# Attention edges of the second graph layer: both sums of a group in one PSUM tile, added by one VectorE instruction, with block numbers read a step ahead

## The chip, the cores and the metric

One NeuronCore of a Trainium2 chip runs the whole program. The metric is the device time of one execution in microseconds (us); lower is better.

## The reference, cut to what matters

Four blocks follow each other on 3125 nodes of width 256, all in fp32: a graph convolution over 50,000 edges, a mixture of 8 experts, an attention layer over the same edges, and a feed-forward block on selected tokens. The change is in the attention layer:

```python
qkv = (h @ W_qkv + b_qkv).reshape(n, 3, H, DH)            # H = 8 heads of DH = 32
q, k, v = (qkv[:, 0], qkv[:, 1], qkv[:, 2])
score = jnp.einsum('ehd,ehd->eh', q[dst], k[src]) * SCALE
ex = jnp.exp(score - segment_max(score, dst)[dst])
denom = segment_sum(ex, dst)
h_new = segment_sum((ex / denom[dst])[:, :, None] * v[src], dst)
```

The edges come sorted by `dst`.

## The kernel before

**Items, groups, chunks.** Nodes are cut into 25 blocks (windows) of 128. An item is 256 edges that are summed into one block. A group is two items (four tiles of 128 edges), and there are 110 groups. The second item of a group goes to the same block as the first or to the next one, never further. `g_row` holds the sum of the two block numbers of each group, so that `both >> 1` is the first block and `(both + 1) >> 1` the second. `item_windows` reads this sum from SBUF into a register of the engine that asks (`value_load`) and works out the two numbers there.

**The stage.** `attention_edges` runs one step for each group. A chunk is four groups; the place of a step in its chunk is 0, 1, 2 or 3. Each engine has its own order of work in a step, written out by hand, and the engines meet only through semaphores. `rounds` writes the first 24 steps out, loops four times over a body of 20 steps, and writes the last ones out. In step r:

- GpSimd gathers the key and value rows of group r + 3 by four indirect DMAs (L1874), once TensorE's sums of group r - 6 are done.
- ScalarE makes the one-hot matrices `hot` of group r + 3 (L1893, L1895) and copies their transpose for group r + 2 from PSUM to `spread` (L1925). At place 1 it also makes the exponentials of the chunk before (L1900, L1912).
- TensorE, in this order: at place 0 the transpose of the scores (L1938), at place 1 `carries` (L1942); the queries of group r + 1, `spread` times the block of `q` (L1949, block numbers read by `item_windows` just ahead); the sums of group r - 6, `hot` times the weighted rows (L1958), one accumulation for each item in its own PSUM tile `a_agg`; at place 0 `tails` (L1963), at place 1 the transpose of the exponentials (L1967); the transpose of `hot` for group r + 2 (L1973); at place 1 `grow` (L1978), which waits for `first` and `diag` of VectorE.
- VectorE, in this order: for each item of group r - 7 one add of PSUM to the running sums (L2009, block numbers read just ahead); the weights on the value rows of group r - 6 (L2015), for which TensorE's sums wait; at place 2 the rescaling of one block (L2021, L2023, with its own read of a block number); queries times keys of group r (L2028); at place 0 the first two scans (L2033 to L2035), at place 1 the second two (L2040 to L2046); the reduction to scores (L2049); at place 0 L2055 to L2057, which wait for `tails`; at place 1 `first` and `diag` (L2061, L2062).

So a chain goes once through each chunk: scores of place 3, L1938, scans, `tails`, L2057, the adds and L2015 and L2028 of place 1, second scans, L2049, L2062, `grow`, and then the queries of place 2.

`need` puts the waits of the next instruction on its engine. These are the adds of before:

```python
wins = item_windows(dve, c, a.n)
for j in range(JG):
    need(dve, s_dg, (s_agg, a.n * JG + j + 1), (s_acc, a.n * JG + j), *([(s_rs, 2 * a.chunk + 2)] if a.place == 0 else []))
    to = window(c.sums, wins[j])
    v.tensor_tensor(to, to, ap[j][:, 0:DM], ALU.add).then_inc(s_acc, 1)
```

Of the kernel before, what the change touches and what calls it, by code (L numbers as in the profile page):

```python
# [23 lines left out]
P = 128  # L24
# [8 lines left out]
CT = 2  # L33
# [298 lines left out]
def item_windows(eng, c, n):  # L332


    both = eng.value_load(c.g_row[0:1, bass.ds(n, 1)], min_val=0, max_val=2 * (NW - 1))
    return both >> 1, (both + 1) >> 1


def window(t, n):
# [1221 lines left out]
def project_qkv(c, A):  # L1561
# [6 lines left out]
    with ExitStack() as s:  # L1568
# [16 lines left out]
        with nc.Block() as block:  # L1585
# [23 lines left out]
            @block.gpsimd  # L1609
            def _(pool):  # L1610
                for t in range(NW):
                    need(pool, s_pg, (s_ab[t % RING], (t // RING + 1) * 16 * TOPK))
                    nc.gpsimd.tensor_tensor(ab[:, t % RING, 0, :], ab[:, t % RING, 0, :], ab[:, t % RING, 1, :], ALU.add).then_inc(s_pr, 1)
                    need(pool, s_pg, (s_pr, t + 1))
                    nc.gpsimd.tensor_tensor(window(c.x, t), window(c.x, t), ab[:, t % RING, 0, :], ALU.add).then_inc(s_x, 1)
                nc.gpsimd.memset(c.sums[:, 0:NW, :], 0.0).then_inc(s_clr, 1)
                pool.wait_ge(s_clr, 1)

            @block.tensor
# [182 lines left out]
class Edges:  # L1802
# [3 lines left out]

    def __init__(self, it, q):
        self.n = it * self.UNROLL + q
        self.slot, self.turn = q % self.RING, it * (self.UNROLL // self.RING) + q // self.RING
        self.pair = q % 2  # L1810
        self.place = q % self.CHUNK
        self.chunk = it * (self.UNROLL // self.CHUNK) + q // self.CHUNK
        self.cslot = (q // self.CHUNK) % 5


def closed(chunk):
# [4 lines left out]
def attention_edges(c, A):  # L1821
# [8 lines left out]
    with ExitStack() as s:  # L1830
# [14 lines left out]
        apart = c.sb("a_apart", [P, IG, P], F32, s)  # L1845
        hot = c.x[:, :, :].rearrange("p t d -> p (t d)")[:, 0:R * IG * P].rearrange("p (s n) -> p s n", n=P)
        qp = [c.ps(f"a_q{p}", [P, IG * D], F32, s) for p in range(2)]
        ap = [c.ps(f"a_agg{p}", [P, 512], F32, s) for p in range(JG)]
        hT = c.ps("a_hotT", [P, IG * P], F32, s)
        misc = c.ps("a_misc", [P, 512], F32, s)  # L1850
        scT, tails, carries, grow, exs = misc[:, 0:P], misc[0:H, 128:128 + 2 * CH], misc[:, 160:196], misc[:, 196:196 + H], misc[:, 256:256 + P]
# [6 lines left out]
        with nc.Block() as block:  # L1858
# [6 lines left out]

            @block.gpsimd
            def _(pool):
                def step(at):
                    g = at(3)
                    if real(g):  # L1870

                        need(pool, c.sem("poolgate"), (s_idx, g.n + 1), (s_agg, (g.n - R + 1) * JG))
                        for j in range(IG):
                            nc.gpsimd.indirect_dma_start(out=rows[:, g.slot * IG + j, 0:2 * D], out_offset=None, in_=c.kv_dram,  # L1874
                                                         in_offset=bass.IndirectOffsetOnAxis(ap=idx[:, g.slot, j:j + 1], axis=0)).then_inc(s_rows[g.slot], 16)
                rounds(pool, step, 4, LAG + 1, Edges)

            @block.scalar
            def _(act):
                act.preload_act_table_set("natural_log_exp_and_others")  # L1880

                def step(at):
                    g = at(4)
                    if real(g):

                        need(act, s_ag, (s_rows[g.slot], g.turn * 64))
                        nc.scalar.copy(idx[:, g.slot, :], c.src_i[:, bass.ds(g.n * IG, IG)]).then_inc(s_idx, 1)
                    g = at(3)
                    if real(g):

                        need(act, s_ag, (s_agg, (g.n - R + 1) * JG), (s_hot, g.n))
                        for j in range(IG):
                            nc.scalar.activation(apart[:, j, :], c.iota_n[:, :], ACT.Abs, bias=c.dst_rel[:, bass.ds(g.n * IG + j, 1)], scale=-1.0).then_inc(s_ap, 1)  # L1893
                        need(act, s_ag, (s_ap, (g.n + 1) * IG))
                        nc.scalar.activation(hot[:, four(g), :], apart[:, :, :], ACT.Relu, bias=1.0, scale=-1.0).then_inc(s_hot, 1)  # L1895
                    i = at(0)
                    if i.place == 1 and closed(i.chunk - 1):
                        ch = i.chunk - 1
                        need(act, s_ag, (s_df, ch + 1), (s_xT, ch))
                        nc.scalar.activation(exT[:, :], diff[:, :], ACT.Exp, scale=SCALE).then_inc(s_exp, 1)  # L1900
                        need(act, s_ag, (s_fl, ch + 1), (s_fi, 2 * ch))
                        nc.scalar.activation(factor[:, :], fall[:, :], ACT.Exp, scale=SCALE).then_inc(s_f, 1)
                        need(act, s_ag, (s_xT, ch + 1))
                        t = 0
                        while t < CH // IG:
                            at_slot = at(t - 1 - CH // IG)
                            k = 1
                            while t + k < CH // IG and at_slot.slot + k < R:
                                k += 1
                            if real(at_slot):  # L1910
                                k = min(k, NIG - at_slot.n) if isinstance(at_slot.n, int) else k
                                last = nc.scalar.copy(rows[:, at_slot.slot * IG:(at_slot.slot + k) * IG, 2 * D:ROW],  # L1912
                                                      exs[:, t * IG * H:(t + k) * IG * H].rearrange("p (t h) -> p t h", h=H))
                            t += k
                        last.then_inc(s_ex, 1)
                    if i.place == 2 and closed(i.chunk):

                        need(act, s_ag, (s_df, i.chunk), (s_cs, 2 * i.chunk))
                        nc.scalar.copy(new[:, :], c.new[:, bass.ds(i.chunk, 1), :].rearrange("p a n -> p (a n)")).then_inc(s_new, 1)
                        nc.scalar.copy(passes[:, :, :], c.passes[:, :, bass.ds(i.chunk, 1), :].rearrange("p w a t -> p w (a t)")).then_inc(s_new, 1)  # L1920
                    h = at(2)
                    if real(h):

                        need(act, s_ag, (s_ht, h.n + 1), (s_q, h.n - 1))
                        nc.scalar.copy(spread[:, h.pair, :, :].rearrange("p a n -> p (a n)"), hT[:, :]).then_inc(s_sp, 1)  # L1925
# [2 lines left out]
            @block.tensor  # L1928
            def _(pe):
                mm, tr = nc.tensor.matmul, nc.tensor.transpose  # L1930

                def step(at):
                    i = at(0)
# [9 lines left out]
                    g = at(1)  # L1943
                    if real(g):

                        wins = item_windows(pe, c, g.n)
                        need(pe, None, (s_sp, g.n + 1), (s_pr, g.n - 1), own=True)
                        for j in range(IG):
                            last = mm(qp[g.pair][:, j * D:(j + 1) * D], spread[:, g.pair, j, :], window(c.q, wins[j // CT]), start=True, stop=True)  # L1949
                        last.then_inc(s_q, 1)  # L1950
                    m = at(-LAG)
                    if real(m):

                        for j in range(JG):
                            need(pe, None, (s_msg, m.n + 1), (s_acc, (m.n - 1) * JG + j + 1), own=True)
                            for half in range(CT):
                                t = m.slot * IG + j * CT + half
                                last = mm(ap[j][:, 0:DM], hot[:, t, :], rows[:, t, D:ROW], start=(half == 0), stop=(half == CT - 1))  # L1958
                            last.then_inc(s_agg, 1)
                    if i.place == 0 and closed(ch):  # L1960

                        need(pe, None, (s_en, ch + 1), own=True)
# [12 lines left out]
                    if i.place == 1 and closed(ch):  # L1975

                        need(pe, None, (s_fi, 2 * ch + 2), (s_ex, ch + 1), own=True)
                        mm(grow, first[:, :], diag[:, :], start=True, stop=True).then_inc(s_gr, 1)  # L1978
                rounds(pe, step, 4, LAG + 1, Edges)

            @block.vector
            def _(dve):
# [2 lines left out]
                flat = lambda t: t.rearrange("p a n -> p (a n)")  # L1985
                back = lambda t: t[:, ::-1]
                own = c.own_tile[:, :].rearrange("p (a t) -> p a t", a=1).broadcast_to([P, 2, CH])

                def linked(ch, n):

# [8 lines left out]
                def step(at):  # L1999
# [2 lines left out]
                    a = at(-LAG - 1)  # L2002
                    if real(a):

                        wins = item_windows(dve, c, a.n)
                        for j in range(JG):
                            need(dve, s_dg, (s_agg, a.n * JG + j + 1), (s_acc, a.n * JG + j), *([(s_rs, 2 * a.chunk + 2)] if a.place == 0 else []))
                            to = window(c.sums, wins[j])
                            v.tensor_tensor(to, to, ap[j][:, 0:DM], ALU.add).then_inc(s_acc, 1)  # L2009
                    m = at(-LAG)  # L2010
                    if real(m):

# [2 lines left out]
                        v.tensor_tensor(by_head(rows[:, four(m), D:2 * D]), by_head(rows[:, four(m), D:2 * D]), ex, ALU.mult).then_inc(s_msg, 1)  # L2015
                    if i.place == 2 and closed(ch):

                        w, _ = item_windows(dve, c, ch * (CH // IG))
                        need(dve, s_dg, (s_gr, ch + 1), (s_acc, (i.n - LAG) * JG))
                        to = c.agg[:, bass.ds(w, 1), 0:D].rearrange("p a (h d) -> p (a h) d", h=H)  # L2020
                        v.scalar_tensor_tensor(to, grow.rearrange("p (h a) -> p h a", a=1).broadcast_to([P, H, DH]), 1.0, to, ALU.add, ALU.mult).then_inc(s_rs, 1)  # L2021
                        to = flat(c.agg[:, bass.ds(w, 1), D:DM])
# [13 lines left out]
                    if i.place == 1 and closed(ch):  # L2036
# [7 lines left out]
                        need(dve, s_dg, (s_exp, ch))  # L2044
                        v.tensor_tensor(diff[:, :], scT, peak[:, :], ALU.subtract).then_inc(s_df, 1)
                        v.tensor_scalar(fall[:, :], c.carried[:, 0, 0:1], peak[0:H, 0:1], 0.0, ALU.subtract, ALU.min).then_inc(s_fl, 1)  # L2046
                    if real(i):
                        need(dve, s_dg, (s_pr, i.n + 1))
                        v.tensor_reduce(sc[:, i.cslot, i.place * IG:(i.place + 1) * IG, :].rearrange("p t h -> p (t h)"),  # L2049
# [357 lines left out]
```

## Time and profile before

| | |
|---|---|
| median of 3 runs | 2358.1 us (2356.45 to 2360.24) |
| profiled execution, first to last instruction | 2476.2 us, mean granted TensorE clock 0.890 |
| PE busy, share of the span | 1900.7 us, 77% |
| DVE busy | 1635.6 us, 66% |
| ACT busy | 1065.9 us, 43% |
| POOL busy | 1127.1 us, 46% |
| sums of the attention edges (L1958), first to last | 1433.5 to 2164.1 us |

The profiled execution is known only by its span; no other time is given for it. It is 118 us longer than the median of the runs. PE is TensorE's matmuls, PEld its weight loads, DVE VectorE, ACT ScalarE, POOL GpSimd; a name with a q at its end is that engine's sequencer. Shares of busy time are averages over stages with different limits, so they don't say what one stage waits for.

### The profile page before, as it was taken

The page shows a single profiled execution, that of the slowest core. Times are in us where ns is not written, and L with a number is a line of the kernel's source. Part 1 is how long each engine was busy: PE and PEld are TensorE (multiplying, and loading weights), DVE is VectorE, ACT ScalarE, POOL GpSimd, SP SyncE. Part 2 cuts the span into 40 slices and gives each one's busy share as a digit, 9 for nine tenths or more (in the row PEclk, how much of TensorE's full clock was granted, in tenths as well). Part 3 has the DMA queues.
Part 4 walks back from the last instruction along what each step waited for, and adds up shares of the span by engine and source line. Part 5 has one row for each costly group of instructions (what it writes and reads, how often), then busy time and mean ns, then how long its engine had stood idle before and what let it go on. Part 6 is the DMA issues. An engine that isn't in the chain of part 4 may idle for free. (4 is left out here: it accounts for less than half of the span.)

```text
span 2476.2 us, 44345 instructions
## 1 busy us (share of the span) xinstructions
PE 1900.7 (77%) x10786; PEld 1621.3 (65%) x10787; DVE 1635.6 (66%) x3035; ACT 1065.9 (43%) x2312; POOL 1127.1 (46%) x1154
## 2 busy tenths in 40 slices
PE   4589899899998989549838477777777777651798
PEld 3478788788887878439827356555655556431698
DVE  4367677677776745425448277778778777687465
ACT  2567677576676635214301344334344343010343
POOL 0455555555554502444434566666667666030200
PEclk8799999999999989569959789999999998785799
DMA  3333233233332212133325555555555555010100
GB/s 98 119 92 99 85 95 97 83 96 92 89 98 84 83 43 83 41 127 121 96 82 191 172 142 153 158 162 153 154 152 166 150 160 153 17 54 2 37 21 32
DMA packets 124320, 255.92 MB, mean 103 GB/s; under 512 B 23428, under 2 KB 68885, under 8 KB 124182
## 3 DMA queue, kind: packets, MB, share of 16 engines
q0 software_dynamic: 61792, 186.60, 26.2%
q1 hardware_dynamic: 61974, 66.65, 8.9%
q10 hardware_dynamic: 416, 1.18, 0.1%
q8 instruction: 43, 0.70, 0.1%
q14 instruction: 95, 0.78, 0.1%
HBM read 221.93 MB, written 34.24 MB: 103 GB/s over the span
## 5 line engine op out<-in xcount | busy, mean ns | idle before, releaser
L1874 POOL DMA_INDIRECT a_rows<-kv_table,a_idx x440 | 474.2, 1078 | 291.1 <-issue 150.6
L317 POOL DMA_INDIRECT e_rows<-h_table,e_idx x440 | 430.3, 978 | 348.9 <-ACT e_idx L324 228.9
L1949 PE MATMUL a_q<-q,a_spread 128*128 x880 | 260.5, 447 | 106.2 <-ACT a_spread L1925 54.9
L1949 PEld LDWEIGHTS a_q<-q,a_spread 128*128 128x128 f32 x880 | 182.8, 218 | 150.3 <-issue 124.4
L695 DVE TENSOR_TENSOR e_msg<-e_w,e_rows 128x1024 f32<-128x1024 f32 x110 | 134.8, 1225 | 197.0 <-PE e_w L614 163.5
L1958 PE MATMUL a_agg<-a_rows,x 128*128 128x264 f32 x880 | 239.7, 420 | 23.4 <-DVE a_rows L2015 15.1
L610 PE MATMUL e_w<-w2h,e_hidl 128*128 128x256 f32 x880 | 251.7, 308 | 0.4 <-DVE e_msg L695 0.4
L582 PE MATMUL e_agg<-e_msg,e_hot 128*128 128x256 f32 x880 | 240.3, 396 | 0.0
L611 PE MATMUL e_w<-w2l,e_hidh 128*128 128x256 f32 x880 | 231.0, 284 | 0.0
L1958 PEld LDWEIGHTS a_agg<-a_rows,x 128*128 128x128 f32 x880 | 180.6, 210 | 71.6 <-issue 21.4
L630 ACT COPY sums<-e_agg x220 | 81.9, 372 | 264.9 <-PE e_agg L582 185.2
L1925 ACT COPY a_spread<-a_hotT 128x512 f32<-128x512 f32 x110 | 64.4, 585 | 300.9 <-PE a_hotT L1973 184.4
L614 PE MATMUL e_w<-w2h,e_hidh 128*128 128x256 f32 x880 | 177.0, 283 | 0.0
L610 PEld LDWEIGHTS e_w<-w2h,e_hidl 128*128 128x128 f32 x880 | 169.9, 193 | 4.2 <-issue 1.1
L611 PEld LDWEIGHTS e_w<-w2l,e_hidh 128*128 128x128 f32 x880 | 169.8, 193 | 3.1
L582 PEld LDWEIGHTS e_agg<-e_msg,e_hot 128*128 128x128 f32 x880 | 151.8, 191 | 16.2
L2009 DVE TENSOR_TENSOR sums<-sums,a_agg 128x264 f32 x220 | 94.3, 429 | 100.5 <-issue 54.0
L2028 DVE TENSOR_TENSOR a_rows<-a_q,a_rows 128x1024 f32<-128x1024 f32 x110 | 133.9, 1217 | 37.1 <-remote 18.4
L1893 ACT ACTIVATE a_apart<-iota_n,dst_rel 128x128 f32<-128x128 f32 x440 | 140.5, 392 | 0.6 <-issue 0.5
L2049 DVE TENSOR_REDUCE a_sc<-a_rows 128x32 f32<-128x1024 f32 x110 | 133.6, 1215 | 8.2 <-issue 0.2
L665 DVE TENSOR_TENSOR e_hidl<-e_hid,e_hidh 128x1024 fp32r<-128x1024 f32 x110 | 136.0, 1236 | 3.4
L682 DVE SCALAR_TENSOR_TENSOR e_hid<-e_soft,e_z 128x1024 f32<-128x1024 f32 x110 | 133.6, 1214 | 6.4 <-ACT e_soft L650 6.4
(419 smaller groups left out, 4605.9 us busy)
## 6 DMA issues: line engine op xcount, KB each, us to landing
e_ea<-in_eaT SPq DMA_DIRECT2D x220, 64.0 KB
m_rows<-expert_rows SPq DMA_DIRECT2D x32, 272.0 KB
e_rows<-h_table,e_idx POOLq DMA_INDIRECT x440
a_rows<-kv_table,a_idx POOLq DMA_INDIRECT x440
q_ab<-expert_out SPq DMA_DIRECT2D x50, 128.0 KB, 3.4
kv_table<-q_kv SPq DMA_DIRECT2D x25, 256.0 KB, 2.0
u_stage<-in_m_w SPq DMA_DIRECT2D x16, 256.0 KB
x<-in_x SPq DMA_DIRECT2D x1, 3200.0 KB, 13.4
```

The source lines that it names most:

```text
L317: c.nc.gpsimd.indirect_dma_start(out=rows[:, g.slot8, j, :], out_offset=None, in_=table, in_offset=bass.IndirectOffsetOnAxis(ap=idx[:, g.s ...
L582: last = mm(bank(wins[j]), hot[:, g.slot4, t, :], msg[:, g.slot4, t, :], start=False, stop=False, skip_group_check=True)
L610: mm(w, hidl[:, g.slot, cols[k]], w2h[:, k, :], start=(k == 0), stop=False)
L611: mm(w, hidh[:, g.slot4, cols[k]], w2l[:, k, :], start=False, stop=False)
L614: last = mm(w, hidh[:, g.slot4, cols[k]], w2h[:, k, :], start=False, stop=(k == KC - 1))
L665: low = lambda to, x, h: v.tensor_tensor(to, x, h.bitcast(F32), ALU.subtract)
L695: v.tensor_tensor(msg[:, g.slot4, :, :], wp[:, :].rearrange("p (a d) -> p a d", a=IG), rows[:, g.slot8, :, :], ALU.mult).then_inc(s_msg, 1)
L1874: nc.gpsimd.indirect_dma_start(out=rows[:, g.slot * IG + j, 0:2 * D], out_offset=None, in_=c.kv_dram, in_offset=bass.IndirectOffsetOnAxis( ...
L1893: nc.scalar.activation(apart[:, j, :], c.iota_n[:, :], ACT.Abs, bias=c.dst_rel[:, bass.ds(g.n * IG + j, 1)], scale=-1.0).then_inc(s_ap, 1)
L1949: last = mm(qp[g.pair][:, j * D:(j + 1) * D], spread[:, g.pair, j, :], window(c.q, wins[j // CT]), start=True, stop=True)
L1958: last = mm(ap[j][:, 0:DM], hot[:, t, :], rows[:, t, D:ROW], start=(half == 0), stop=(half == CT - 1))
L2028: v.tensor_tensor(keys, qp[i.pair][:, :].rearrange("p (a d) -> p a d", a=IG), keys, ALU.mult).then_inc(s_pr, 1)
```

## The change

In `attention_edges`:

- The two PSUM tiles of the sums become one tile of two neighbouring banks. A group's first item is summed into bank 0. The second goes into bank `moved`, 0 or 1, which is the parity of the group's number in `g_row`, that is the distance of its two blocks; the bank comes from a register of TensorE. So that bank 1 holds zeros where nothing is moved, a matmul of a zero tile `none` (fp32r, 264 columns) starts bank 1 in every group.
- VectorE adds both banks, 528 columns, to the two blocks from `both >> 1` on in one instruction. It waits for both items' sums. The semaphores `s_agg` and `s_acc` count groups and no longer items.
- `Ahead` reads block numbers a step ahead and keeps them in registers. TensorE reads both its numbers (queries and sums) of the next step between its queries and its sums. VectorE reads the number of its adds between the scans and L2049 of the step before, and the block number of place 2's rescaling at the same spot of place 1. Where the step that would have read ahead is in another part of the program (the first step of the loop's body, and the first after it) the number is read at its use.
- GpSimd clears one block more of the sums, and the zero tile once.

```diff
-                nc.gpsimd.memset(c.sums[:, 0:NW, :], 0.0).then_inc(s_clr, 1)
+                nc.gpsimd.memset(c.sums[:, :, :], 0.0).then_inc(s_clr, 1)
...
+class Ahead:
+    def __init__(self, load):
+        self.load, self.kept = load, {}
+    def take(self, step, name, n):
+        value = self.kept.pop((step, name), None)
+        return self.load(n) if value is None else value
+    def fetch(self, step, name, n):
+        self.kept[(step, name)] = self.load(n)
...
-        ap = [c.ps(f"a_agg{p}", [P, 512], F32, s) for p in range(JG)]
+        ap = c.ps("a_agg", [P, JG, 512], F32, s)
+        none = c.sb("a_none", [P, DM], F32R, s)
...
+                nc.gpsimd.memset(none[:, :].bitcast(F32), 0.0).then_inc(s_none, 1)
...
@@ in the TensorE block
-                        wins = item_windows(pe, c, g.n)
+                        both = ahead.take(i.step, "q", g.n)
+                        wins = both >> 1, (both + 1) >> 1
...
                     if real(m):
+                        moved = ahead.take(i.step, "sums", m.n) & 1
+                    if real(at(2)):
+                        ahead.fetch(i.then, "q", at(2).n)
+                    if real(at(1 - LAG)):
+                        ahead.fetch(i.then, "sums", at(1 - LAG).n)
+                    if real(m):
+                        need(pe, None, (s_msg, m.n + 1), (s_acc, m.n), own=True)
+                        mm(ap[:, 1, 0:DM], none[:, 0:P], none[:, 0:DM], start=True, stop=False, skip_group_check=True)
                         for j in range(JG):
-                            need(pe, None, (s_msg, m.n + 1), (s_acc, (m.n - 1) * JG + j + 1), own=True)
+                            to = ap[:, 0, 0:DM] if j == 0 else ap[:, bass.ds(moved, 1), 0:DM].rearrange("p a d -> p (a d)")
                             for half in range(CT):
                                 t = m.slot * IG + j * CT + half
-                                last = mm(ap[j][:, 0:DM], hot[:, t, :], rows[:, t, D:ROW], start=(half == 0), stop=(half == CT - 1))
-                            last.then_inc(s_agg, 1)
+                                last = mm(to, hot[:, t, :], rows[:, t, D:ROW], start=(j == 0 and half == 0), stop=False, skip_group_check=True)
+                        last.then_inc(s_agg, 1)
...
@@ in the VectorE block
-                        wins = item_windows(dve, c, a.n)
-                        for j in range(JG):
-                            need(dve, s_dg, (s_agg, a.n * JG + j + 1), (s_acc, a.n * JG + j), *([(s_rs, 2 * a.chunk + 2)] if a.place == 0 else []))
-                            to = window(c.sums, wins[j])
-                            v.tensor_tensor(to, to, ap[j][:, 0:DM], ALU.add).then_inc(s_acc, 1)
+                        w = ahead.take(i.step, "sums", a.n)
+                        need(dve, s_dg, (s_agg, a.n + 1), (s_acc, a.n), *([(s_rs, 2 * a.chunk + 2)] if a.place == 0 else []))
+                        to = c.sums[:, bass.ds(w, JG), :]
+                        v.tensor_tensor(to, to, ap[:, :, 0:DM], ALU.add).then_inc(s_acc, 1)
...
-                        w, _ = item_windows(dve, c, ch * (CH // IG))
+                        w = ahead.take(i.step, "crossing", ch * (CH // IG))
...
+                    if real(at(-LAG)):
+                        ahead.fetch(i.then, "sums", at(-LAG).n)
+                    if i.place == 1 and closed(ch):
+                        ahead.fetch(i.then, "crossing", ch * (CH // IG))
                     if real(i):
                         need(dve, s_dg, (s_pr, i.n + 1))
                         v.tensor_reduce(sc[:, i.cslot, i.place * IG:(i.place + 1) * IG, :].rearrange("p t h -> p (t h)"),
                                        rows[:, four(i), 0:D].rearrange("p t (h d) -> p t h d", h=H), AX.X, ALU.add).then_inc(s_sc, 1)
```

## Rows read from the trace of the kernel before

**Rows 1.** The page: its first line.

```profile
span 2476.2 us, 44345 instructions
```

**Rows 2.** One line's instructions, L1942: two matmuls in each chunk.

```profile
L1942 PE MATMUL a_misc<-carried,heads_of_row x56: 272/293/423, 1420.9 to 2147.3; 8*128 8x34 f32 x56
```

**Rows 3.** Timeline, places 3 and 0: start us, duration us, engine, line; idle before.

```profile
1700.71 1.99 PE L1949 MATMUL a_q<-q,a_spread 128*128 x8 [0.62 <-ACT a_spread L1925]
...
1705.88 1.99 PE L1949 MATMUL a_q<-q,a_spread 128*128 x8 [0.92 <-issue]
...
1709.14 1.22 DVE L2049 TENSOR_REDUCE a_sc<-a_rows 128x32 f32<-128x1024 f32 x1
...
1710.49 0.32 PE L1938 MATMUL a_misc<-ident,a_sc 128*128 128x128 f32 x1
...
1711.54 1.99 PE L1949 MATMUL a_q<-q,a_spread 128*128 x8 [0.72 <-issue]
...
1714.74 0.19 DVE L2035 TENSOR_TENSOR a_ends<-a_peak,own_tile 128x32 f32<-128x32 f32 x1
1714.88 1.22 DVE L2049 TENSOR_REDUCE a_sc<-a_rows 128x32 f32<-128x1024 f32 x1
...
1715.24 0.23 PE L1963 MATMUL a_misc<-a_ends,rows_of_head 128*8 128x32 f32 x2
...
1717.12 0.14 DVE L2055 COPY carried<-carried 8x1 f32<-8x1 f32 x1 [1.02 <-DMA expert_out<-m_ys,m_to]
```

**Rows 4.** Timeline of the same chunk, place 1 and the queries of place 2.

```profile
1717.58 0.15 DVE L2057 TENSOR_TENSOR_SCAN carried<-a_passes,a_misc 8x16 f32<-8x16 f32 x1
...
1718.56 0.43 DVE L2009 TENSOR_TENSOR sums<-sums,a_agg 128x264 f32 x1 [0.83 <-issue]
...
1719.63 1.22 DVE L2015 TENSOR_TENSOR a_rows<-a_rows 128x1024 f32<-128x1024 f32 x1
...
1723.94 0.29 DVE L2045 TENSOR_TENSOR a_diff<-a_misc,a_peak 128x128 f32<-128x128 f32 x1 [0.26 <-DVE a_peak L2043]
...
1724.27 1.20 DVE L2049 TENSOR_REDUCE a_sc<-a_rows 128x32 f32<-128x1024 f32 x1
...
1725.59 0.21 DVE L2062 SCALAR_TENSOR_TENSOR a_diag<-ident,a_factor 8x8 f32<-8x8 f32 x1
...
1725.85 0.38 PE L1978 MATMUL a_misc<-a_diag,a_first 8*128 8x8 f32 x2 [0.28 <-DVE a_diag L2062]
...
1726.84 2.43 PEld L1949 LDWEIGHTS a_q<-q,a_spread 128*128 128x128 f32 x8 [0.70 <-issue]
```

**Rows 5.** Instructions of L335 (`item_windows`) on VectorE's sequencer: durations ns min/median/max.

```profile
L335 DVEq FUSED_REGOPS  x234: 46/190/197, 1429.4 to 2159.7; - x117
...
L335 DVEq TENSOR_LOAD <-g_row x138: 300/310/325, 1429.1 to 2159.4; - x138
...
L335 DVEq SEQ_ASSERT  x138: 23/23/33, 1429.7 to 2160.0; - x138
```

**Rows 6.** Instructions of L335 from 1702.5 to 1703.0 us, TensorE's sequencer.

```profile
L335 PEldq TENSOR_LOAD <-g_row x1: 308/308/308, 1702.9 to 1702.9; - x1
```

**Rows 7.** Windows: length; busy PE, PEld, DVE, ACT, POOL; granted clock; DMA share, GB/s.

```profile
1726.80:1733.70 6.90, 5.93 (x21) 4.68 (x21) 5.63 (x9) 2.51 (x9) 2.79 (x3) 0.75 0.42 114
```

**Rows 8.** Windows of one chunk each, from one L1942 to the next.

```profile
1744.10:1773.40 29.30, 21.34 (x89) 16.75 (x89) 21.23 (x36) 11.60 (x37) 17.61 (x17) 0.88 0.56 158
...
1880.90:1905.70 24.80, 18.99 (x89) 14.45 (x89) 20.91 (x36) 10.99 (x36) 18.76 (x17) 1.00 0.61 170
```

**Rows 9.** Groups by line: VectorE adds from PSUM of 256 and 512 columns.

```profile
L1689 DVE TENSOR_TENSOR q_kv<-q_p,q_b 128x512 f32<-128x512 f32 x25 | 17.0, 680 | 0.0
...
L1688 DVE TENSOR_TENSOR q<-q_p,q_b 128x256 f32<-128x256 f32 x25 | 10.6, 422 | 15.5 <-issue 14.1 <-PE q_p L1639 1.4
```

**Rows 10.** Timeline of the projection before: fp32r matmuls of 256 columns in a row.

```profile
1357.96 0.28 PE L1636 MATMUL q_p<-q_wh,q_xTl 128*128 128x256 f32 x1
...
1358.08 0.28 PE L1637 MATMUL q_p<-q_wl,q_xTh 128*128 128x256 f32 x1
```

More of the change, by code:

```diff
@@ L336, in item_windows, with item_pair @@
     return both >> 1, (both + 1) >> 1
+def item_pair(eng, c, n):
+    return eng.value_load(c.g_row[0:1, bass.ds(n, 1)], min_val=0, max_val=2 * (NW - 1))
 def window(t, n):
@@ L1808, in __init__ @@
         self.n = it * self.UNROLL + q
+        self.step = self.n if isinstance(self.n, int) else ("loop", q)
+        self.then = self.n + 1 if isinstance(self.n, int) else ("loop", q + 1)
         self.slot, self.turn = q % self.RING, it * (self.UNROLL // self.RING) + q // self.RING
@@ L1847, in attention_edges @@
         qp = [c.ps(f"a_q{p}", [P, IG * D], F32, s) for p in range(2)]
-        ap = [c.ps(f"a_agg{p}", [P, 512], F32, s) for p in range(JG)]
+        ap = c.ps("a_agg", [P, JG, 512], F32, s)
+        none = c.sb("a_none", [P, DM], F32R, s)
+        s_none = c.sem("a_none")
         hT = c.ps("a_hotT", [P, IG * P], F32, s)
@@ L1870, in step @@
                     if real(g):
-                        need(pool, c.sem("poolgate"), (s_idx, g.n + 1), (s_agg, (g.n - R + 1) * JG))
+                        need(pool, c.sem("poolgate"), (s_idx, g.n + 1), (s_agg, g.n - R + 1))
                         for j in range(IG):
@@ L1889, in step @@
                     if real(g):
-                        need(act, s_ag, (s_agg, (g.n - R + 1) * JG), (s_hot, g.n))
+                        need(act, s_ag, (s_agg, g.n - R + 1), (s_hot, g.n))
                         for j in range(IG):
@@ L1930, in _ @@
                 mm, tr = nc.tensor.matmul, nc.tensor.transpose
+                ahead = Ahead(lambda n: item_pair(pe, c, n))
                 def step(at):
@@ L1978, in step @@
                         mm(grow, first[:, :], diag[:, :], start=True, stop=True).then_inc(s_gr, 1)
+                pe.wait_ge(s_none, 1)
                 rounds(pe, step, 4, LAG + 1, Edges)
@@ L1987, in _ @@
                 own = c.own_tile[:, :].rearrange("p (a t) -> p a t", a=1).broadcast_to([P, 2, CH])
+                ahead = Ahead(lambda n: item_pair(dve, c, n) >> 1)
                 def linked(ch, n):
@@ L2016, in step @@
                     if i.place == 2 and closed(ch):
-                        w, _ = item_windows(dve, c, ch * (CH // IG))
-                        need(dve, s_dg, (s_gr, ch + 1), (s_acc, (i.n - LAG) * JG))
+                        w = ahead.take(i.step, "crossing", ch * (CH // IG))
+                        need(dve, s_dg, (s_gr, ch + 1), (s_acc, i.n - LAG))
                         to = c.agg[:, bass.ds(w, 1), 0:D].rearrange("p a (h d) -> p (a h) d", h=H)
```

## The prediction

> **What bounds the kernel now.** I read the page first, for the span [rows 1], then the windows and the timeline of the attention edges, because busy shares over the whole program don't say what this stage waits for. The stage repeats by chunks of four groups. L1942 runs twice a chunk, so its 56 instructions from 1420.9 to 2147.3 us are 28 chunks, 26.9 us apart on the mean [rows 2]. That makes about 27 periods; a tenth of a microsecond in each is 2.7 us, 0.11% of the 2476.2 us span [rows 1]. The profiled span is 118 us above the median of the runs; I carry the difference worked out in the span over to the median unscaled.
>
> Next I followed one chunk in the timeline, asking at each instruction what it waited for. It falls into two parts.
>
> *From the queries of place 2 to L2055.* TensorE is nearly the limit. Queries start at 1700.71, 1705.88 and 1711.54 [rows 3]: 5.17 us apart, then 5.66. The 5.17 is TensorE's own round (queries, sums, transpose, then ScalarE's copy, then queries). The 5.66 is VectorE's doing: L1938 at 1710.49 waits for the scores, whose reduction ends at 1710.36, and behind it TensorE reads its block number, so that its queries come 1.05 us after L1938 [rows 3]. Later, L2049 of place 0 ends at 1716.10 but L2055 starts only at 1717.12, waiting for `tails`, which TensorE started at 1715.24 [rows 3]. I have no cause for that delay. Where the delay is this long, it hides whatever VectorE does just before.
>
> *From L2055 to the queries of the next place 2.* Here VectorE is the limit and TensorE waits. L2057 ends at 1717.73, the first add starts 0.83 later, L2015 starts 1.07 after the add, then the scans run in a chain to L2045 and L2049; L2062 ends at 1725.80, L1978 starts at 1725.85, and the queries 0.99 after that [rows 4]. In this part a block number's read is plainly visible: on VectorE it is a load of 0.31 us, register work of up to 0.19 and 0.05, and an assertion of 0.02 [rows 5], 0.57 together, and the engine has nothing else to do during it.
>
> **The change, part by part.**
>
> *One add in place of two, place 1.* The stretch from the end of L2057 to L2015 is 1.90 us: 0.83 idle, two adds of 0.43 with 0.29 between them, less an overlap of 0.08 with L2015 (1.07 in all) [rows 4]. The merged add has 264 columns more. PSUM adds of 256 and 512 columns take 422 and 680 ns [rows 9], 1.01 ns a column, so it takes 0.43 + 0.27 = 0.70 us, and L2015 starts 0.62 after it. The idle time loses the read's 0.57, leaving 0.26. So 1.90 becomes 0.88: 1.02 off. Bounds: the width costs nothing (1.3 off) or the full second add of 0.43 (0.86 off).
>
> *The reads move in front of L2049.* At places 2 and 3, L2049 waits for the 1.2 us multiplication L2028 anyway, and a read of 0.57 fits inside. At places 0 and 1 that multiplication is long over and scans lie between, so L2049 follows them at once today: at place 1 it starts 0.33 after L2045 starts [rows 4]. The changed kernel issues two reads there, that of the next adds and that of the rescaling. The second costs nothing today, since it runs under L2015. Two reads are 1.14 us; they can start when L2046 has been issued, right behind L2045, and the waits and issue of L2049 come after them. I put L2049 at 1.4 instead of 0.33 after L2045: 1.1 later. `first`, `diag`, L1978 and the queries of place 2 are queued behind it, so all of that lies on the path. Bounds: nothing, if sequencer and engine overlap in a way that I don't see, and 1.3, with a read taken at the longest row of each of its parts.
>
> *TensorE's reads.* Behind L1978 the read goes: the queries come 0.99 after it now, and a load of 0.31 with part of the register work goes away [rows 4, 6], 0.45 off. Behind L1938 the same goes. The new reads stand between queries and sums, two in each step, about 1.1 us. Queries run for 1.99 us [rows 3], and the sequencer runs ahead of the engine: its load at 1702.9 [rows 6] stands behind the sums' and the transposes' issue while the engine is still at work on that step, which began its queries at 1700.71. So I cost them at nothing. Their cover is the 1.99 us of queries; if it were gone, a step would cost up to 1.1 us. The Trainium skill (TensorE: Matmul & The Clock Gate, "Architectural detail: the array is 16× 32×32, not 1× 128×128") gives TensorE a queue 64 deep; by it too the 16 records of a step's queries and loads could be issued ahead and the sum would be the same, while VectorE's 8 would not hide the reads of place 1, since the wait before them is on the scans.
>
> *The zero matmul.* No row has it. Fp32r matmuls of 256 columns in a row start 0.12 us apart [rows 10]; alone one takes 0.28. I take 0.12, because it stands in a row with the queries and the sums. At place 1 TensorE waits later anyway; at the other three it counts: +0.35 a chunk (upper bound 0.84, lower 0, where VectorE is the limit).
>
> *The faster VectorE at places 2 and 3.* Each step saves 0.45 by the merged add, and place 3 also the gap of a read. That removes the 0.49 by which 5.66 exceeds 5.17 [rows 3], but only in chunks where VectorE is that late. In chunks whose clock has fallen TensorE is later instead. I take 0.3 off.
>
> *Place 0.* The add now waits for the second item's sum, where it started after the first one's; and L2049 comes 0.57 later for the read. In the chunk of [rows 3] this hides in the 1.02 us before L2055. In a chunk without this delay up to 0.9 shows. I take +0.15. The wider clearing and the zero tile happen once, off the path, and the one-off cost is under the 0.42 of a 256-column add [rows 9]. At the five joints between written-out steps and loop the reads fall back to their old place, at most 1 us in all, left out.
>
> *The sum for a chunk.* L2055 to place 2: -1.02 + 1.1 - 0.45 = -0.37. Place 2 to L2055: +0.35 - 0.3 + 0.15 = +0.2. Together -0.17, times 27 = -4.6 us. The forecast is 2358.1 - 4.6, about 2353.5 us.
>
> **The rivals.**
>
> *A. The reads at place 1 are covered after all, or cost half.* For it: nothing in the trace shows a read in this spot, and each of today's visible ones stands in front of an instruction that needs its register, which L2049 doesn't. Against it: the sequencer works in order, and L2049 stands behind both reads. It would give back 0.55 to 1.1 a chunk, 15 to 30 us: about 2331 to 2339.
>
> *B. The clock (slower).* TensorE's granted clock falls in some chunks: 1.00 through a chunk of 24.8 us, 0.88 through one of 29.3 [rows 8]. In [rows 7] it is 0.75 over 6.9 us that begin with the queries of place 2, against 5.17 for the same work at full clock [rows 3]: 1.7 us more. These falls from 2.4 to 1.2 GHz come behind place 1, where TensorE waits for VectorE. With L2049 1.1 us late, L1978 waits longer behind the transpose while everything before it has become earlier, so the wait just before the queries grows by about 1 us. The mean chunk of 26.9 us [rows 2] lies about midway between the two of [rows 8], so by an estimate from these rows some 13 have no such fall yet. If six more get one, that is 10 us and the sum turns to +5; if all, +17. It decides from three more chunks on (5 us). [...] Time: 2360 to 2380, most likely about 2364.
>
> *C. TensorE's own reads show.* If only 0.2 us of the 1.1 at each of three places isn't covered, 16 us: 2370. Against it speaks [rows 6].
>
> *D. It all cancels, no change.* If the delay ahead of L2055 belongs to the profiled execution alone, place 0's read shows in every chunk, and -0.17 becomes about zero: 2356 to 2360.
>
> **How the numbers follow.** The forecast's own case holds from 2348 to 2356 and has 0.37. A has 0.17, B 0.2, C 0.08, D 0.18. Within 0.2% (4.7 us, about what a measurement of this kernel can tell from no change) lie D and nearly half of the first case. Faster: 0.22 of the first case and A, 0.39. Slower: B and C, 0.28. Same: 0.33. Cases of both signs hold most of the chance, so the range goes from A's 2336 to 2371, which takes in C; the likeliest case's own is 2348 to 2356.
>
> **What would show it.** Right: one L2009 a group, about 0.70 us; 0.26 idle after L2057 in place of 0.83, and L2015 about 0.9 after L2057's end; L2049 of place 1 about 1.4 after L2045's start; queries of place 2 about 0.5 behind L1978; a zero matmul of 0.12 spacing ahead of the sums; chunks about 26.7 us apart. Wrong: L2049 close behind L2046 (A), more windows of 0.75 clock and longer stretches from place 2's queries (B), a gap on TensorE between queries and sums (C). The whole is a small difference of large terms, so an error of 0.2 us in any of them moves the result by 5 us, more than it is.

## The result, and the profile after

The changed kernel takes 2375.2 us (median of 4 runs, 2373.02 to 2375.64) against 2359.17 us before: a ratio of 1.0069, interval 1.0054 to 1.0084. It is 16 us slower, where 4.6 us faster was forecast with a range up to 2371. The profiled execution has a span of 2373.6 us at a granted clock of 0.904, near the runs. The profile of before had been 118 us above its runs, so a second one was taken (label x0_before below): 2351.7 us. All comparisons from here on are against that one, except where a group of rows is named.

The stage, from the second chunk's L1942 (L1969 in the changed kernel) to the 27th's, 25 chunks, first in the kernel before (second profile), then in the changed one. The first numbers are the window and its length, then busy PE, PEld, DVE, ACT and POOL, then the granted clock:

```profile
1356.90:1998.60 641.70, 497.09 (x2196) 378.83 (x2196) 523.56 (x900) 269.93 (x817) 429.32 (x397) 0.96 0.58 164
```

```profile
1354.40:2022.00 667.60, 519.72 (x2296) 407.43 (x2296) 509.30 (x801) 269.68 (x814) 405.12 (x396) 0.92 0.55 157
```

That is 25.67 us a chunk before and 26.70 after, 1.03 more; the forecast was 0.17 less. VectorE has become less busy (509 for 524 us) and the clock has fallen from 0.96 to 0.92. The 26 us that the stage lost are more than the 22 us between the two profiled spans; the rest of the program moved a little the other way, which I did not follow up.

The changed kernel's timeline, the lines that answer to [rows 4] (L2098 is the old L2057, L2046 the add, L2052 the old L2015, L2082 the old L2045, L2090 the reduction, L2103 the old L2062, L2014 `grow`, L1977 the queries):

```profile
1650.15 0.15 DVE L2098 TENSOR_TENSOR_SCAN carried<-a_passes,a_misc 8x16 f32<-8x16 f32 x1
1650.35 0.70 DVE L2046 TENSOR_TENSOR sums<-sums,a_agg 128x528 f32 x1
...
1650.97 1.22 DVE L2052 TENSOR_TENSOR a_rows<-a_rows 128x1024 f32<-128x1024 f32 x1
...
1655.28 0.29 DVE L2082 TENSOR_TENSOR a_diff<-a_misc,a_peak 128x128 f32<-128x128 f32 x1 [0.26 <-DVE a_peak L2080]
...
1656.91 1.22 DVE L2090 TENSOR_REDUCE a_sc<-a_rows 128x32 f32<-128x1024 f32 x1 [1.23 <-issue]
...
1658.50 0.38 PE L2014 MATMUL a_misc<-a_diag,a_first 8*128 8x8 f32 x2 [1.59 <-DVE a_diag L2103]
...
1658.81 1.99 PE L1977 MATMUL a_q<-q,a_spread 128*128 x8
...
1664.05 1.99 PE L1977 MATMUL a_q<-q,a_spread 128*128 x8 [0.91 <-ACT a_spread L1951]
```

The merged add takes 0.70 us, and from the end of L2098 to L2052 it is 0.67 us where it was 1.90. The reduction starts 1.63 us after L2082 where it was 0.33, with 1.23 idle in front of it: that is the two reads. And TensorE waits 1.59 us in front of `grow` where it waited 0.28 [rows 4]. The queries follow `grow` after 0.31, and the next ones 5.24 later, 0.12 above the 5.12 of an undisturbed round before.

The next group is from another chunk of the same kernel, the same wait and what follows:

```profile
1736.78 0.59 PE L2014 MATMUL a_misc<-a_diag,a_first 8*128 8x8 f32 x2 [1.58 <-DVE a_diag L2103]
1737.30 3.06 PEld L1977 LDWEIGHTS a_q<-q,a_spread 128*128 128x128 f32 x8
1737.30 3.78 PE L1977 MATMUL a_q<-q,a_spread 128*128 x8
...
1741.10 2.58 PE L1994 MATMUL a_agg<-a_rows,x 128*128 128x264 f32 x8
```

The same eight matmuls take 3.78 us and not 1.99, and the sums 2.58 and not 1.94. The windows of the changed kernel show why. The first two are chunks, the third begins with these queries:

```profile
1650.40:1674.90 24.50, 18.73 (x92) 14.91 (x92) 20.24 (x32) 11.01 (x35) 16.32 (x16) 1.00 0.61 171
...
1728.20:1755.90 27.70, 21.72 (x93) 16.87 (x93) 20.41 (x33) 11.00 (x34) 16.39 (x17) 0.88 0.54 152
1737.30:1744.00 6.70, 6.70 (x22) 5.35 (x21) 3.94 (x7) 0.94 (x3) 1.71 (x2) 0.62 0.40 116
```

TensorE is busy all of the 6.70 us, at a mean granted clock of 0.62: part of it at 1.2 and the rest at 2.4 GHz. I call it a fall when the queries of place 3 come more than 6 us behind those of place 2. In the profiled executions there are 11 in 25 chunks before and 18 in 25 after. The mean of this distance is 5.97 us before and 6.84 after. The falls after are also longer: 12 of the 18 have a distance of 7.4 us or more, against 2 of the 11 before. In the 12, `grow` itself is already slow, as above (0.59 us for 0.38).

Two neighbouring chunks of the kernel before, one with a fall and one without:

```profile
1614.00:1639.70 25.70, 20.33 (x89) 15.66 (x89) 21.00 (x36) 10.49 (x34) 16.97 (x16) 0.93 0.54 154
1639.70:1664.50 24.80, 19.09 (x89) 14.39 (x89) 20.83 (x36) 11.40 (x36) 18.09 (x17) 1.00 0.59 169
```

They are 0.9 us apart, the two of the changed kernel above 3.2. Three of the 25 chunks, five apart, are longer in both kernels (28.88 and 28.87 us on the mean, falls included), mostly between the queries of place 0 and the next L1942. I did not follow that up. Over the other 22, a chunk without a fall takes 24.70 us before and 24.71 after, and one with a fall 25.87 before and 27.20 after. So the change is neutral where the clock stays up. What it costs is more falls, and dearer ones.

### The profile page after: what moved, and what is told of

It is laid out like the page before. It is cut to its first block and busy times, and to the rows that moved or that the text cites. A ratio compares the mean times of both kernels' runs of the same rounds, so it can differ in the third digit from the quotient of the medians.

```text
span 2373.6 us, 44454 instructions
## 1 busy us (share of the span) xinstructions
PE 1879.5 (79%) x10896; PEld 1615.0 (68%) x10897; DVE 1620.3 (68%) x2925; ACT 1065.9 (45%) x2312; POOL 1105.4 (47%) x1155
## 5 line engine op out<-in xcount | busy, mean ns | idle before, releaser
L1900 POOL DMA_INDIRECT a_rows<-kv_table,a_idx x440 | 448.6, 1020 | 261.4 <-issue 209.2
L1977 PE MATMUL a_q<-q,a_spread 128*128 x880 | 254.5, 439 | 50.1 <-ACT a_spread L1951 50.1
L1977 PEld LDWEIGHTS a_q<-q,a_spread 128*128 128x128 f32 x880 | 178.8, 214 | 89.9 <-issue 63.7
L1994 PE MATMUL a_agg<-a_rows,x 128*128 128x264 f32 x880 | 234.9, 414 | 0.0
L2090 DVE TENSOR_REDUCE a_sc<-a_rows 128x32 f32<-128x1024 f32 x110 | 134.2, 1220 | 57.8 <-issue 49.7
L2065 DVE TENSOR_TENSOR a_rows<-a_q,a_rows 128x1024 f32<-128x1024 f32 x110 | 133.6, 1214 | 23.3 <-PE a_q L1977 12.9
L2046 DVE TENSOR_TENSOR sums<-sums,a_agg 128x528 f32 x110 | 77.0, 700 | 91.4 <-PE a_agg L1994 78.9
```

Source lines behind the costliest of these rows:

```text
L1994: last = mm(to, hot[:, t, :], rows[:, t, D:ROW], start=(j == 0 and half == 0), stop=False, skip_group_check=True)
```

## The experiments

The kernel before was timed again beside each set of experiments: medians of 2357.7, 2356.9, 2357.1 and 2358.2 us. Each ratio is to the kernel before of its own set; it is estimated from all runs and need not be the quotient of the two medians. Falls are counted in the one profiled execution of a kernel, and executions differ: the kernel before ran from 2348.6 us at a granted clock of 0.913 to 2367.6 at 0.901. The theory: reads in front of the reduction delay `grow`, and in the longer wait TensorE's clock falls. The main rival: TensorE's own additions (zero matmul, wait for both sums, reads) cost the time.

**x0_before.** The kernel before, unchanged.

> The kernel before, unchanged, for a profile whose span is near its run time (the one shown was 118 us longer than the median). Both theories: span 2355 to 2361 us. The clock theory: the time from the queries of place 2 to those of place 3 is near 5.2 us in more chunks than in the changed kernel (there 8 of 26), and the delay between tails and L2055 that I could not explain is gone. Rival (the added work itself makes the slowdown, the clock has no part): as many long stretches as in the changed kernel.

Span 2351.7 us, one run of 2353.4, a little under the range expected. This is the row of a chunk's end that answers to [rows 3]:

```profile
1638.64 0.23 PE L1963 MATMUL a_misc<-a_ends,rows_of_head 128*8 128x32 f32 x2
...
1639.02 0.14 DVE L2055 COPY carried<-carried 8x1 f32<-8x1 f32 x1
```

L2055 follows `tails` after 0.38 us, where [rows 3] have 1.88; no chunk has more than 1.04 (in the first profile half of them had 1.57 or more). The delay belonged to the first profiled execution. The falls are 11 in 25 chunks, fewer than after, as the theory wants.

**e1_vector_reads_at_use.** VectorE's four lines that read ahead are taken out:

```diff
-                    if real(at(-LAG)):
-                        ahead.fetch(i.then, "sums", at(-LAG).n)
-                    if i.place == 1 and closed(ch):
-                        ahead.fetch(i.then, "crossing", ch * (CH // IG))
```

> The changed kernel with VectorE's block numbers read at their use again; merged add, zero matmul and TensorE's reads ahead stay. Theory (the two reads ahead of the reduction at place 1 delay it by 1.3 us, the wait of TensorE that follows lets its clock fall): per chunk 1.3 and 0.6 us come back, 0.8 us is lost ahead of the add, fewer falls of the clock; 2335 to 2355 us. Rival (the zero matmul and the wait for both sums on TensorE's side cost the time): within 0.3% of the changed kernel, 2368 to 2382 us.

2327.35 us, ratio 0.9888 (0.9845 to 0.9930): 48 us below the changed kernel, more than I had expected, with 6 falls in 25 chunks. The merge, the zero matmul and TensorE's reads are all still in it, so the rival is out. A chunk takes 24.41 us. (The profiled execution was the fastest of the four, 8 us under their median.)

**e2_reads_behind_multiply.** The same four lines directly behind the multiplication L2065, before the scans:

```diff
                         v.tensor_tensor(keys, qp[i.pair][:, :].rearrange("p (a d) -> p a d", a=IG), keys, ALU.mult).then_inc(s_pr, 1)
+                    if real(at(-LAG)):
+                        ahead.fetch(i.then, "sums", at(-LAG).n)
+                    if i.place == 1 and closed(ch):
+                        ahead.fetch(i.then, "crossing", ch * (CH // IG))
```

> The changed kernel with the same reads of VectorE issued right behind the multiplication of queries and keys, ahead of the scans. Theory: the reads run under that 1.2 us instruction, both delays of the reduction go (1.3 and 0.6 us a chunk) and so do part of the falls of the clock: 50 to 65 us below the changed kernel, 2310 to 2327 us. Rival (the time is lost on TensorE): within 0.3% of the changed kernel.

2309.96 us, ratio 0.9798 (0.9766 to 0.9831), 65 us below the changed kernel. In its timeline the reduction stands next to the scans again, and `grow` waits 0.22 here and 0.28 us on the mean:

```profile
1675.27 0.29 DVE L2086 TENSOR_TENSOR a_diff<-a_misc,a_peak 128x128 f32<-128x128 f32 x1 [0.26 <-DVE a_peak L2084]
...
1675.60 1.20 DVE L2090 TENSOR_REDUCE a_sc<-a_rows 128x32 f32<-128x1024 f32 x1
...
1677.18 0.38 PE L2014 MATMUL a_misc<-a_diag,a_first 8*128 8x8 f32 x2 [0.22 <-DVE a_diag L2103]
```

The same reads, issued behind the 1.22 us multiplication and ahead of the scans, cost nothing: from L1969 to the subtraction L2086 it is 5.01 us on the mean, as in the changed kernel, where VectorE has no read in that stretch. Falls: 11 in 25.

**e3_tensor_reads_at_use.** TensorE's two `ahead.fetch` are taken out of the changed kernel, with the conditions around them.

> The changed kernel with TensorE's two block numbers read at their use again. Theory (TensorE's reads ahead are covered and save 0.5 to 0.7 us ahead of place 2's queries): 10 to 25 us slower than the changed kernel, 2385 to 2400 us. Rival (they show between queries and sums): faster than the changed kernel, 2355 to 2368 us.

2383.0 us, ratio 1.0116 (1.0074 to 1.0157), 8 us above the changed kernel. The queries come 0.99 us behind `grow` again. The direction is the theory's, the size is just under its range, and the chunks are no longer than in the changed kernel (26.71 for 26.70, though this profiled execution is 7 us under the median of its runs): 16 falls in 25 chunks for 18. From the queries of place 3 to those of place 0 it is 5.24 us, after 5.26 with the reads in between. So TensorE's reads ahead are covered. What they save, 0.55 us a chunk from L1969 to the queries of place 2, was given back in the stretch behind these, which is 0.50 longer in the changed kernel.

**e4_fill_one_wait.** To the changed kernel, three matmuls are added whose result is overwritten, in the wait ahead of `grow`:

```diff
                     if i.place == 1 and closed(ch):
+                        if real(i):
+                            need(pe, None, (s_pr, i.n + 1), own=True)
+                            for _ in range(3):
+                                mm(qp[i.pair][:, 0:D], c.ident[:, :], c.q[:, 0, :], start=True, stop=True)
                         need(pe, None, (s_fi, 2 * ch + 2), (s_ex, ch + 1), own=True)
```

> The changed kernel with three more fp32 matmuls of 256 columns on TensorE at place 1 of each chunk, in the wait ahead of grow (1.6 us); their result is overwritten, the output stays the reference's. They are work, so by themselves they can only cost. Theory (the longer wait there is what lets the clock fall): the clock falls in fewer than the 18 of 26 chunks, at 1.7 us each; 5 to 20 us below the changed kernel, 2355 to 2370 us. Rival (the clock falls for another reason): as many falls, 0 to 10 us above it.

2334.75 us, ratio 0.9901 (0.9883 to 0.9920): 40 us below the changed kernel, by nothing but work added, and 20 below the range expected. No fall is left in 25 chunks. The wait and the queries in this kernel's timeline:

```profile
1637.62 1.46 PE L2016 MATMUL a_q<-q,ident 128*128 128x256 f32 x6
...
1639.37 0.38 PE L2018 MATMUL a_misc<-a_diag,a_first 8*128 8x8 f32 x2 [0.29 <-DVE a_diag L2107]
...
1639.68 1.99 PE L1977 MATMUL a_q<-q,a_spread 128*128 x8
...
1644.92 1.34 PE L1977 MATMUL a_q<-q,a_spread 128*128 x5 [0.91 <-ACT a_spread L1951]
```

and its 25 chunks in one window, at 0.99, 25.01 us a chunk:

```profile
1356.80:1982.10 625.30, 509.71 (x2446) 402.01 (x2446) 508.20 (x801) 269.64 (x814) 406.42 (x396) 0.99 0.60 167
```

The reduction is as late as in the changed kernel, `grow` too; only the clock differs. So 40 of the changed kernel's microseconds are the clock, more than its whole loss. The Trainium skill (TensorE: Matmul & The Clock Gate, "HAM oscillation — how this bites in real kernels") lays falls to half clock to waits between groups of matmuls. The waits of its case, for DMA, are longer than any here, so it does not by itself foretell these falls; this pair of runs shows that in this kernel it was enough to fill a wait of 1.6 us.

**e5_fill_both_waits.** The same, and three matmuls also ahead of the transpose of the exponentials (L2003).

> As the last one, with three such matmuls also in the wait ahead of the transpose of the exponentials (1.5 us). Theory: hardly a fall is left in the chunks, up to 25 us below the changed kernel, 2348 to 2365 us. Rival: as many falls, 5 to 15 us above it.

2338.74 us, ratio 0.9919 (0.9903 to 0.9936). No fall in 25 chunks either, a chunk of 25.03: the second filler had nothing left to win. Like e4 it lies under the range expected.

**e6_rescale_read_at_use.** Only the read for the rescaling goes back to place 2:

```diff
-                    if i.place == 1 and closed(ch):
-                        ahead.fetch(i.then, "crossing", ch * (CH // IG))
```

> The changed kernel with one thing undone: the block number of the rescaling is read at place 2 again, at its use. Theory: the reduction of place 1 comes 0.6 us earlier, the read is hidden under the weighting at place 2, and the wait ahead of place 2's queries shortens: 15 to 35 us below the changed kernel, 2340 to 2360 us. Rival (a read costs nothing where its value isn't needed at once): no difference.

2334.88 us, ratio 0.9894 (0.9863 to 0.9925): 40 us below the changed kernel, somewhat more than expected, with 11 falls in 25 chunks. Its runs spread widely, from 2327.4 us at a clock of 0.915 to 2348.2 at 0.907, and the profiled one is the slowest. The reduction starts 0.89 behind the subtraction L2082 that ends the scans, 0.74 less than with two reads. In that execution a chunk is 1.30 us shorter than in the changed kernel: 0.76 up to the queries of place 2, and 0.53 behind them, where the falls are. One read whose value nobody needed for another 4 us cost this.

**e7_reads_moved_no_merge.** The kernel before with VectorE's reads behind the multiplication, and nothing else.

```diff
-                        wins = item_windows(dve, c, a.n)
+                        both = ahead.take(i.step, "sums", a.n)
+                        wins = both >> 1, (both + 1) >> 1
...
-                        w, _ = item_windows(dve, c, ch * (CH // IG))
+                        w = ahead.take(i.step, "crossing", ch * (CH // IG)) >> 1
```

The reads that fill these registers are the four lines of e2, at the same spot.

> The kernel before with VectorE's reads issued a step ahead, behind the multiplication of queries and keys, and nothing else: two adds, two tiles, no zero matmul, TensorE's reads at their use. It prices the merge against the kernel with the reads at that spot and the whole change (2310 us). Theory: 0.6 to 0.8 us a chunk off place 1, so 2333 to 2345 us; the merge and TensorE's reads ahead are then worth 23 to 35 us. Rival (the merge costs as much as it saves): 2305 to 2315 us.

2339.73 us, ratio 0.9923 (0.9906 to 0.9939), as expected. But it has 17 falls in 25 chunks, though its wait ahead of `grow` is as short as before (0.29 us). The clock took part of what it had gained, as e11 shows: the same kernel with a wait filled is another 33 us faster.

**e8_reads_moved_and_fill.** e2, with the three matmuls ahead of the transpose of the exponentials. That is where e2 has its longest wait at place 1 (1.31 us on the mean, 1.60 at most).

> The changed kernel with VectorE's reads behind the multiplication, and three idle-time matmuls on TensorE ahead of the transpose of the exponentials, at place 1. Theory (what is left between this kernel and the full clock is 11 falls of 1.7 us): 15 to 20 us below the same kernel without them, 2288 to 2298 us. Rival (with the wait ahead of grow gone, the remaining falls have another cause): 2308 to 2320 us.

2285.96 us, ratio 0.9695 (0.9668 to 0.9722). It is the fastest version, 3.0% below the kernel before, it leaves nothing out, and it is 24 us below e2 where 15 to 20 were expected. Its 25 chunks:

```profile
1352.20:1936.20 584.00, 506.44 (x2447) 398.99 (x2447) 506.52 (x801) 270.69 (x817) 406.66 (x398) 1.00 0.64 180
```

23.36 us a chunk, clock 1.00, no fall.

**e9_before_and_fill.** The kernel before with those three matmuls, also ahead of the transpose of the exponentials; e4 has them in the other wait.

> The kernel before with only those three matmuls at place 1. It says how much of the changed kernel's loss is the clock and how much is work, both at full clock: the changed kernel with three such matmuls took 2334.8 us. Theory: 12 to 20 us below the kernel before, 2337 to 2345 us, so that at full clock the change is worth 0 to 10 us. Rival: no change, 2354 to 2362 us.

2346.52 us (10 runs), ratio 0.9954 (0.9934 to 0.9975), just above the theory's range. Nine falls in 25 chunks remain, so it doesn't show the kernel before at full clock, for which it was meant. Here the filler removed few, and I can't say why it removed all of them in e8 and e11. The kernel before with the filler ahead of `grow`, as in e4, was not tried.

**e11_no_merge_and_fill.** e7 with the three matmuls.

> The kernel before with VectorE's reads behind the multiplication, not merged, and the three idle-time matmuls at place 1. Beside the merged kernel with both it prices the merge and TensorE's reads ahead with the clock held up in both. Theory (merge 0.46 and TensorE's read 0.36 off place 1 to 2, zero matmul 0.36 on): 12 to 20 us above that kernel, 2303 to 2315 us. Rival (the merge gives nothing once the clock is held up): within 4 us of it.

2306.51 us, ratio 0.9790 (0.9768 to 0.9812), no fall in 25 chunks, 23.89 us a chunk. It is 20.5 us above e8, just over the 12 to 20 expected; by the chunks it is 0.53 in each of 27, 14 us. With the clock up in both, 14 to 20 us is what the merge and TensorE's reads ahead are worth together.

**e12_zero_twice.** e8 with the line of the zero matmul written twice.

> The fastest kernel so far (reads behind the multiplication, idle-time matmuls at place 1; 2286.0 us) with the zero matmul issued twice in a row in every group; the output stays the reference's. It prices the zero matmul by doubling it. Theory (0.12 us where TensorE is the limit, three places of 27 chunks): 8 to 13 us more, 2294 to 2299 us. Rival (it is hidden by waits, or too short to matter): within 3 us, 2283 to 2289 us.

2299.59 us, ratio 0.9747 (0.9715 to 0.9779), 14 us above e8 and just over the range expected; by the ratios it is 12. A chunk takes 23.65 for 23.36 us. Of the 0.29, 0.11 and 0.12 are in the rounds behind the queries of places 2 and 3, and the rest behind those of place 0. At place 1 it costs nothing. The rest of the 12 us lies outside these 25 chunks or in the spread of the runs. A version without the zero matmul was written but gave no time, so its price rests on this run and on the rounds of 5.24 us for 5.12.

## Why the prediction was wrong

It was wrong in sign. The costs of the single edits at place 1 were nearly right. The term that decided, the clock, was left out of the sum: it stood as rival B, with a chance of 0.2. The cost at place 0 was put too low.

*The merged add, place 1.* Forecast -1.02, measured -1.23 (1.90 to 0.67). The add itself is 0.70, as worked out; only the gap before it was smaller, 0.05 for 0.26. So the read had cost 0.78 there, and not the 0.57 of its parts.

*The reads in front of the reduction, place 1.* Forecast +1.1, measured +1.30: the two take 1.30 us, where twice the sum of their parts is 1.14; in e6 one takes 0.56.

*TensorE's read behind L1978.* Forecast -0.45, measured -0.68 where the clock is up, -0.58 on the mean. The stretch from L1942 to the queries of place 2 went from 9.04 to 8.69 us on the mean, -0.35, and the forecast of the three terms was -0.37. That it fits so well is partly luck: three errors of 0.1 to 0.2 us nearly cancel.

*TensorE's reads between queries and sums: nothing.* Right: a round is 5.24 for 5.12 us, and the 0.12 are the zero matmul, as forecast from [rows 10]; e12 confirms the size by doubling it.

*VectorE's gain at place 3.* Forecast -0.3 and the zero matmul's +0.12; the queries of place 0 come 5.26 behind those of place 3 on the mean, after 5.29 before. In chunks without a fall it is 5.30 after 5.39, so VectorE's gain is 0.2 there. Behind a fall it was 5.13 before, with nothing to gain, and the 0.12 shows.

*Place 0.* Forecast +0.15, with the zero matmul's +0.12; measured +0.54 for the stretch from its queries to the next chunk's L1942 (5.91 for 5.37). I had let the delay of up to 1.88 us ahead of L2055 [rows 3] hide the read. That delay wasn't there in the second profile. A profile that stands 118 us above its runs should have warned me that its waits were not the runs'.

*The clock.* This is the step that failed. I had the place (queries of place 2), the cause (a longer wait just before them) and a price (1.7 us), and treated it as a mishap that needed six new falls. Seven came. From place 2's queries to place 3's the mean went up by 0.87 us a chunk, 24 us over the 27 chunks, and without falls it would have gone up by 0.12. The other three stretches (-0.35, -0.03, +0.54) come to +0.16.

The price was wrong too. Before, a chunk with a fall was 1.2 us longer than one without (25.87 for 24.70): the fall itself took 1.8, and 0.65 came back behind it, up to the next L1942. In the changed kernel it is 2.5 (27.20 for 24.71): 2.25 for the fall, 0.3 ahead of the queries of place 2, and nothing comes back. A likely reason, which no run isolates, is that VectorE was late at places 3 and 0 before and could catch up behind a fall, while now the read at place 0 holds it up in every chunk.

e4 shows the clock's part directly: the changed kernel with its wait filled is 40 us faster, at 2334.8. The kernel before would, by an estimate, come to about 2344 without its 11 falls (1.2 us each, 13 us in 25 chunks, 14 in 27). Between that and the even chunks without a fall (24.70 and 24.71), the change as written is worth from nothing to some 9 us at full clock. The forecast's 4.6 lies within that, and the clock turned it into a loss of 16.

The count of falls was luck in part. I took [rows 8]'s chunk of 29.3 us for what the clock costs; 2.3 us of it are the fall, and most of the rest is the delay ahead of L2055 that the second profile does not have. The "some 13" chunks without a fall that I got from it are 14 of 25 in the second profile and 16 in the first.

*The rivals.* A (the reads are covered) is false where they stand and true behind the multiplication (e2). B is what happened: 2375 us, within its 2360 to 2380 though not near its 2364. C (TensorE's reads show) is false by the round of 5.24 and by e3. D was right about the delay ahead of L2055, and right that everything else cancels in a chunk without a fall; what it missed is the clock.

*What stays open.* Which chunks get a fall is not a matter of the length of that one wait: e7 has the short wait and 17 falls, e1 has the same and 6, and the filler left 9 in the kernel before. That filling the wait removes the falls of the changed kernel is shown; a rule that would give their number in the others isn't.

## What to carry to other kernels

A read issued ahead was free here under an instruction that was running, and cost its full time elsewhere: put it directly behind the longest instruction of the engine's order, not where the engine has nothing left to run. When an edit lengthens a wait of TensorE in front of its densest work, put the price of a clock fall into the sum and not among the accidents, and test it with a few matmuls whose result is thrown away; here three of them gave 40 us back. Take a fall's price from whole chunks, with and without one, since part of it can come back later. And an execution profiled far above the runs is not the one to read waits from: take a second one first.

## What the runs showed of the hardware

Adding six matmul records (1.46 us) to a wait of 1.6 us raised the granted clock of the stage from 0.92 to 0.99 and removed all 18 falls (e4). One value read ahead on VectorE moved the next instruction by 0.56 us when nothing ran (e6) and two moved it by 1.30 (the changed kernel), while two moved it by nothing when issued behind a 1.22 us multiplication (e2). A read whose value was used only 4 us later still held up the instruction behind it. A fall to half clock made a chunk 1.2 us longer in one kernel and 2.5 in the other.
